# Near bias of one head pair instead of two added by TensorE; GpSimd multiplies for seven pairs

## The edit

`PE_PAIRS` loses pair 7 (heads 14 and 15). Its near bias, in chunks 25, 27, 29 and 31 of each batch, is now multiplied in by GpSimd, as for the other six pairs. What is derived from the list follows: the bf16 near table holds one pair, the float32 table seven, and the preparation of both tables changes accordingly.

```diff
-PE_PAIRS = (1, 7)
+PE_PAIRS = (1,)
 POOL_PAIRS = tuple(i for i in range(H // 2) if i not in PE_PAIRS)
 HP, HB = 2 * len(POOL_PAIRS), 2 * len(PE_PAIRS)
```

## The program it belongs to

```python
scores = jnp.einsum('bshd,bhkd->bhsk', q, k)
rel = jnp.arange(K)[None, :] - jnp.arange(S)[:, None]
buckets = _relative_position_bucket(rel)
bias = rel_bias[buckets].transpose(2, 0, 1)[None]
scores = scores + bias
attn = jax.nn.softmax(scores.astype(jnp.float32), axis=-1).astype(scores.dtype)
out = jnp.einsum('bhsk,bhkd->bshd', attn, v).reshape(B, S, E)
return out @ Wo
```

## Baseline

| | value |
|---|---|
| time, median of 3 runs | 1248.26 us |
| the profiled execution's own time | 1250.36 us |
| its span | 1248.3 us |
| mean granted TensorE clock | 0.96 |
| TensorE busy | 1127.3 us (90%) |
| VectorE busy | 798.8 us (64%) |
| GpSimd busy | 656.2 us (53%) |
| ScalarE busy | 595.3 us (48%) |

### Its profile

How to read it: one execution, slowest core, us unless ns; L and a number is a source line. 1 busy time by engine, 2 the same in 40 slices (tenths; PEclk the granted TensorE clock), 3 DMA queues, 4 the chain that set the end, 5 groups by cost and what they waited for, 6 DMA issues and landing times. The chain is left out here.

```text
span 1248.3 us, 23817 instructions
## 1 busy us (share of the span) xinstructions
PE 1127.3 (90%) x5707; PEld 661.2 (53%) x5708; DVE 798.8 (64%) x2062; ACT 595.3 (48%) x1471; POOL 656.2 (53%) x681
## 2 busy tenths in 40 slices
PE   4689579999999999999997999699999999999876
PEld 1345313344444343434443465488888888888632
DVE  4366388878889898989852444255555555555766
ACT  0245315667676767666766232244444444444300
POOL 0001013535388888888888676255555555555500
PEclk9989858999999999999999999899999999999989
DMA  6967998866577777676321873385555555555798
GB/s 151 160 236 261 268 125 128 95 87 101 87 138 161 148 146 158 134 169 134 125 103 70 340 298 119 107 317 170 169 172 163 168 165 165 174 166 168 270 360 347
DMA packets 121507, 219.21 MB, mean 176 GB/s; under 512 B 19721, under 2 KB 95200, under 8 KB 118260
## 3 DMA queue, kind: packets, MB, share of 16 engines
q1 hardware_dynamic: 97244, 157.49, 52.4%
q0 software_dynamic: 19968, 56.67, 12.6%
q10 hardware_dynamic: 4224, 4.19, 1.0%
HBM read 126.90 MB, written 95.56 MB: 178 GB/s over the span
## 5 line engine op out<-in xcount | busy, mean ns | idle before, releaser
L699 DVE TENSOR_REDUCE at_nm<-at_s 128x1 f32<-128x512 f32 x512 | 325.4, 681 | 74.7 <-PE at_s L1141 70.8
L950 ACT ACTIVATE at_pr<-at_st 128x512 f32<-128x512 f32 x512 | 283.5, 598 | 138.8 <-PE at_st L1155 115.7
L1479 POOL DMA_INDIRECT y<-ex_y,ex_wi x224 | 220.3, 983 | 182.3 <-issue 111.4
L1060 POOL TENSOR_TENSOR at_pr<-at_pr,weights 128x436 f32<-128x436 f32 (+1 forms) x192 | 214.3, 1121 | 111.7 <-ACT at_pr L950 109.4
L1572 PE MATMUL ex_up<-weights,ex_xT 128*128 x896 | 234.8, 385 | 5.2 <-issue 5.2
L1141 PE MATMUL at_s<-weights 96*128 96x512 bf16 x512 | 204.8, 405 | 30.9 <-PEq L243 14.7
L1080 POOL DMA_INDIRECT slots<-rt_rows,rt_slots x192 | 189.5, 987 | 57.6 <-issue 44.9
L1155 PE MATMUL at_st<-weights 111*128 111x512 bf16 x512 | 193.1, 385 | 1.1 <-ACT at_pr L950 0.7
L1572 PEld LDWEIGHTS ex_up<-weights,ex_xT 128*128 128x128 f32 x896 | 167.3, 191 | 40.9 <-issue 19.5
L1500 ACT ACTIVATE ex_sg<-ex_up 128x128 f32<-128x128 f32 x224 | 62.1, 277 | 209.3 <-PE ex_up L1572 209.3
L1175 PE MATMUL at_o<-at_pr,at_vt 128*32 128x512 f32 x1024 | 137.2, 608 | 10.0 <-POOL at_pr L1060 10.0
(11 more groups left out here) (175 smaller groups left out, 1252.4 us busy)
## 6 DMA issues: line engine op xcount, KB each, us to landing
ex_x<-slots SPq DMA_DIRECT2D x224, 160.0 KB, 2.3
weights<-parts SPq DMA_DIRECT2D x192, 128.0 KB
weights<-y SPq DMA_DIRECT2D x16, 1536.0 KB, 13.2
parts<-pr_parts SPq DMA_DIRECT2D x8, 1536.0 KB, 5.6
weights<-in_experts SPq DMA_DIRECT2D x8, 1536.0 KB, 22.0
slots<-rt_padrow SPq DMA_DIRECT2D x33, 160.0 KB, 2.7
pr_x<-in_x SPq DMA_DIRECT2D x8, 512.0 KB, 8.1
pr_cT<-in_ctxT SPq DMA_DIRECT2D x8, 512.0 KB, 8.2
```

Source lines behind the costliest of these rows:

```text
L699: v.reduce_max(nm[:, j:j + 1], sp_[j % 3][:, :], X, negate=True).then_inc(c["mx"].sem, 1)
L950: s.activation(pr[k % 4][:, j, :], st_[m % 3][:, :], ACT.Exp).then_inc(c["ex"].sem, 1)
L1060: g_.tensor_tensor(pr[k % 4][:, :, lo:hi], pr[k % 4][:, :, lo:hi], near[:, h_:h_ + 2, at:at + hi - lo], ALU.mult).then_inc(c["mul"].sem, 1)
L1479: g.indirect_dma_start(sc["y"], bass.IndirectOffsetOnAxis(ap=wi[u][:, 1:2].bitcast(U32), axis=0), y[u % YR][:, :], None, bounds_check=NY - ...
```

## Forecast, written ahead of the run

GpSimd was taken to set the pace in the last eight chunks from batch 2 on. 19 us lost less 5 us won gave +14 us, rounded down to +13 us for hidden idle time: 1261 us, range 1249 to 1271 us.

## On the chip

The kernel now needs 1.4% more time.

The changed kernel takes 1265.04 us (median of four runs, 1264.77 to 1269.08) against 1248.86 us before in the same session: 1.36% more, ratio 1.0136 with a 95% interval of 1.0114 to 1.0159. The profiled execution's span went from 1248.3 to 1263.1 us.

What follows compares the result with a forecast made beforehand.

Steps and rivals of the forecast that it cites:

- The main cause: Chunks 24 to 31, batches 2 to 7: with a multiply and a scatter in every chunk GpSimd sets the pace; 19 us lost.
- Eight multiplied chunks need 18.6 us, where they take some 15 today: Last eight chunks of a batch with scatters: 4 x 2.50 + 4 x 2.16 us on GpSimd, an excess of 3.7 us.
- About 3 us a batch that TensorE could really give back, 5 us in batches 0 and 1: Near-bias matmuls removed from TensorE: about 3 us a batch under a 32 us ceiling; 5 us won in scatter-free batches 0 and 1.
- The excess can't be stored for long, +3 us for each of batches 2 to 6: Chunks 24 to 31: four probability buffers tie TensorE to the multiplies, so most of the 3.7 us excess stays, +3 us each.
- the 0.7 us forecast: Chunks 0 to 7: these may win back 0.7 us of the 3.7 us excess.
- +4 us for batch 7: Last batch of attention: TensorE has no scores to compute and waits soonest for GpSimd, so 4 us lost.
- The part behind attention: Everything after the attention stage: the prediction has no term for it, its sum covers batches 0 to 7 only.
- The rival, that the buffers absorb the lag and 8 x 3 us come back (1224 us): All eight batches: TensorE stays the limit, buffers absorb GpSimd's lag, 1224 us; faster by over 0.2% had chance 0.12.

## Afterwards

### Why the prediction held, and which of its steps missed

The prediction was 1261 us in a range of 1249 to 1271 us; 1265.04 us was measured, 16.2 us more than before where 13 were forecast. Direction and mechanism were right. Most terms of the sum were mis-sized and partly cancel: attention lost 10.7 us where 14 were forecast, and 4.1 us arose behind attention, where nothing was forecast. That the loss came out only 3 us from the forecast one is partly luck.

**The main cause, as forecast.** GpSimd issues a row scatter in each of chunks 20 to 31 from batch 2 on. Pair 7's multiply added to those chunks makes GpSimd run back to back, and TensorE's value matmuls wait for it: 36.1 us in all against 10.0 us before. With the new multiplies cut to 8 columns the kernel took 1242.0 us (one run) instead of 1265.0; with equally many multiplies cut in chunks that hold no scatter it took 1262.1 us, and batches 3 to 6 changed by less than 0.1 us (64.8 us). With the multiplies added to the kernel before, and no matmul removed, it took 1266.0 us, as much as after the change, and batch 1, which has no scatters, stayed at 61.2 us. So it is the multiplies' duration, in the chunks that hold scatters, and neither the hand-over nor GpSimd's total.

**"Eight multiplied chunks need 18.6 us, where they take some 15 today": right.** Measured 18.65 and 15.41 us, start to start, an excess of 3.24 us where 3.7 were forecast.

**"About 3 us a batch that TensorE could really give back, 5 us in batches 0 and 1": somewhat high.** These batches gained 1.9 and 2.2 us, 4.1 us in all. The 4 us of busy time per batch that the matmuls showed overlap their neighbours.

**"The excess can't be stored for long, +3 us for each of batches 2 to 6": this step missed.** They lost 2.15, 1.23, 1.23, 1.23 and 2.28 us, 8.1 us where 15 were forecast. Chunks 24 to 31 do lose 3.24 us (18.65 - 15.41). Chunks 0 to 7 win back 0.82 us (14.37 instead of 15.19 us from multiply to multiply), near the 0.7 us forecast. But chunks 12 to 19, with no scatters, win back another 1.20 us (469.15 to 481.55 after, 468.65 to 482.25 before), which the prediction left out: GpSimd arrives there with a longer queue of finished exponentials and works it off (four multiplies back to back from 469.15 us, where two were from 468.65 us before), so the lag was stored through chunks 0 to 19 of the next batch.

**"+4 us for batch 7": too low.** It lost 6.66 us. GpSimd's stretch from the multiply of chunk 24 to that of chunk 30 took 14.29 us instead of 10.93, near what was forecast. Another 3.0 us stand behind chunk 30 (5.19 instead of 2.15 us to ScalarE's last copy), which the forecast left out: the last chunk's multiply now has to be done before the last value matmuls, and these took 1.94 us at a granted clock of 0.50 instead of 1.06 us at 1.00.

**The part behind attention was taken as unchanged.** Attention ends 10.7 us later, and the span grew by 14.8 us. The other 4.1 us arise later. From the end of attention to the end of the program seven traces (before, after and five variants) show 554.7 to 559.2 us, with the kernel before at the lower end. About 2.0 us of the 4.1 arise before the first result rows of the experts are written, where the granted clock was 0.72 after and 0.78 before in the 23 to 24 us behind the last scatter. Another 2.2 us arise during the experts (381.9 against 379.7 us), at a clock of 1.00 in both. What makes up the difference, chance or the change, is not settled. The profiled execution of the kernel before was itself 1.5 us slower than its median, which is why the spans differ by 14.8 us and the medians by 16.2 us.

**The rival, that the buffers absorb the lag and 8 x 3 us come back (1224 us), fell** on both counts: with no near bias at all for the pair the kernel still took 1245.1 us. TensorE's relief alone is worth about 2 us in each of batches 0 to 2 and 0.3 us over the last two, where GpSimd sets the pace. In batches 3 to 5 a VectorE addition stood behind a GpSimd multiply for 1.75 us; where TensorE's granted clock fell after it the relief was lost (64.3 and 64.4 us against 63.5 and 63.6 before), and where it did not 0.8 us were left (62.7 against 63.5). With short multiplies instead of none the addition met no multiply, and the same batches took 61.2 to 61.4 us.

### What to carry to other kernels

An engine that is busy for half of the span may be full in the very chunks to which work is moved: add up its instructions per chunk, start to start and with all that it issues there, before trusting its share. Work moved to a helper engine costs nothing in chunks where that engine waits, and up to its whole duration in chunks where it doesn't and the others wait for it: shortening four multiplies a batch was worth 3.5 us in one place and nothing in another. Some of such a lag is worked off later where the helper has slack, so the loss is to be followed over a full period and not only over the chunks that were loaded.

### What the runs showed of the hardware

A scatter of 128 rows holds GpSimd for 1.04 us start to start when a multiply follows it (484.32 to 485.36 us in the run with the short multiplies), and for 1.26 to 1.27 us when another scatter follows, as in the stretch behind attention of the kernel before:

```profile
695.21 0.96 POOL L1080 DMA_INDIRECT slots<-rt_rows,rt_slots  x1 [0.30 <-issue]
696.47 0.96 POOL L1080 DMA_INDIRECT slots<-rt_rows,rt_slots  x1 [0.30 <-issue]
```

VectorE's addition of two 128x128 float32 operands in SBUF took 0.28 us with no multiply beside it, 0.90 us in the kernel before, and 1.75 us with the bias of the pair left out. Those of 0.90 and 1.75 us all ended 0.15 or 0.16 us after the end of a GpSimd multiply that they overlapped, and one that overlapped only a scatter (at 502.70 us in the kernel after) took 0.28 us. By the Trainium skill, SBUF — State Buffer, section "Who interferes with whom", a VectorE instruction with two SBUF inputs contends with a GpSimd instruction that reads SBUF, and the later one fully blocks; the ends right behind the multiply agree with that. Four additions, however (those of 1.75 us, batches 3 to 6), are shown as starting 0.6 us before the multiply, while a scatter ran, so the addition was not the later one, and that is not explained here.

A stall of TensorE of 1.75 to 1.76 us was followed by a lower granted clock in two batches and not in a third. With the bias of the pair left out it was 0.50 from 502 to 504 us, behind the stall that ended at 500.09 us, and 1.00 from 565 to 569 us, behind the stall that ended at 564.46 us. The two batches with the fallen clock took 64.3 and 64.4 us and the third 62.7 us; an estimate from these three is that the fallen clock cost 1.6 us a batch.
